# A graph layer on 100,000 nodes: scatters in lumps of four groups, an earlier first turn of the nodes, and a shared end of the normalisation

## The chip, the cores and the metric

The kernel runs on one core of a Trainium2 chip. The metric is the time of one execution on the device in microseconds (us), the median of several runs. The names of the engines in the profile are PE (TensorE), DVE (VectorE), ACT (ScalarE), POOL (GpSimd) and SP (SyncE, which only issues DMAs here).

## What is computed

One layer of message passing, then a residual and a layer normalisation without weights. There are 100,000 nodes of 128 numbers and 25,000 edges, given by `src` and `dst`, with `dst` sorted.

```python
def _L0_gnn_ref(node_features, edge_indices, ...):
    src = edge_indices[:, 0]
    dst = edge_indices[:, 1]
    edge_input = jnp.concatenate([node_features[src], node_features[dst]], axis=-1)
    h = jax.nn.relu(edge_input @ msg_w1 + msg_b1)
    message = h @ msg_w2 + msg_b2
    messages = jax.ops.segment_sum(message, dst, num_segments=node_features.shape[0])
    update_input = jnp.concatenate([node_features, messages], axis=-1)
    u = jax.nn.relu(update_input @ upd_w1 + upd_b1)
    return u @ upd_w2 + upd_b2
x = _layernorm(x + _L0_gnn_ref(x, jnp.stack([src, dst], axis=1), ...), axis=-1)
```

## The kernel before, in words

The nodes are worked through in 49 node groups of 2048 (128 partitions x 16 rows, so a tile of 1 MB), the edges in 49 edge groups of 512 (128 partitions x 4). Every node is first updated as if it had no incoming edge, normalised and stored by a plain DMA (`store`, on SP's queue). Each edge group computes the result for the nodes that its edges end in: a scan along the sorted edges sums the messages (`sum_edges`), and the last edge of a node holds the node's finished row. These rows are then scattered over the plain ones. A scatter must therefore come after the store of the node group that holds its rows.

The program has `STEPS` = 50 steps. Step t works on node group t (four quarters `turn`, `node_pre`, `node_relu`, `rows_out`, `residual`) and on edge group t - 1 (`turn` of its source and destination rows, `ends_pre`, `message`, `sum_edges`, `destination_pre`, `edge_update`); the edge group's last product and residual, and the normalisation of everything of step t, are made in step t + 1 and partly t + 2. The normalisation's 20 blocks of 128 columns are shared out by a table: ScalarE has `ACT_RUNS` (0 to 3, 4 to 5, 6 to 10, 11 to 14), VectorE has `DVE_RUNS` (15 to 17, 18 to 19); 0 to 15 are node blocks, 16 to 19 edge blocks. Each engine's order is written out by hand in its own `step` function, and they meet only at semaphores.

POOL issues all indirect DMAs, each for 128 rows (one column of indices): four for a group's source rows (`gather_src`), four for its destination rows (`gather_dst`), four to scatter a group (`scatter_group`). Its order stands at the end of its block: for g = 0 to 48 gather group g, and after g = 8, 10, ..., 48 scatter two groups, g - 8 and g - 7 (`LATE` = 7); groups 42 to 48 are scattered at the end. Gathered rows go into rings of `AHEAD` = 8 groups, so a gather waits for the group eight before it: source rows until PE has turned them, destination rows until VectorE has added them (`residual` of "edge"). Edge results lie in a ring of `EDGE_RING` = 10 groups, and that residual waits for the scatter of the group ten before. `scatter_group(g)` waits until VectorE has normalised group g, until the node store of group g + 1 has landed (L965), and for groups 47 and 48 until the last store has (L967). In front of it stands a branch on a flag (`near`) that sends a group elsewhere if its destinations lie too far on, which doesn't happen with these inputs. A few source rows and the last 40 edges are fetched and sent row by row by SP and ScalarE (`gather_by_row`, `scatter_last_rows`), which read the row numbers into registers first.

At the start ScalarE's queue loads the indices of the first `FIRST` = 2 groups directly into one-edge-per-partition form, so that POOL can begin. For the others the lists are loaded as rows, cast to float by VectorE, turned by PE (`turn_lists`) and cast back into tables by VectorE (`make_tables`). PE turns the lists first and the first node tile after them. The output bias is split into three bf16 parts, each copied four times next to each other (`b_split`, 12 small casts), and sent to three partitions.

At the end, in step 49, there are no nodes left. ScalarE normalises blocks 0 to 5 of node group 48 in the step, and blocks 6 to 14 (nine activations) after the last edge relu; SP then stores the group.

Of the kernel before, what the change touches and what calls it, by code (L numbers as in the profile page):

```python
# [22 lines left out]
EDGE_RING = 10  # L23
LATE = 7
# [3 lines left out]
FIRST = 2  # L28
# [12 lines left out]
def gnn_resnorm(nc, x, src, dst, msg_w1, msg_b1, msg_w2, msg_b2, upd_w1, upd_b1, upd_w2, upd_b2, out):  # L41
# [55 lines left out]
    with ExitStack() as ctx:  # L97
# [26 lines left out]
        b_split = sb("b_split", [1, 3, QUAD, P], BF16)  # L124
# [132 lines left out]
        def scatter_last_rows(eng, kind, first, n, done):  # L257

            eng.wait_ge(out_rows_made, 1)
            c, g = COLS - 1, GROUPS - 1  # L260
            _, index = nc.values_load_multi_w_load_instructions(
                out_rows[c % P:c % P + 1, first:first + n], engines=[kind],
                min_val=0, max_val=N - 1, skip_runtime_bounds_check_because="what lies outside of the output is skipped")
            eng.wait_ge(dve_normed, g + 2)
            eng.wait_ge(z_stored[g % RING], stored(g))
            for p, i in enumerate(index):
                eng.dma_start(out[bass.ds(i, 1), :], edge_z[first + p:first + p + 1, g % EDGE_RING, QUAD - 1, :],
                              bounds_check="skip_entire_dma").then_inc(done, 16)
# [10 lines left out]
        def _(sp):  # L279
# [98 lines left out]
            for k in range(3):  # L378
                sp.dma_start(b_parts[k:k + 1, :], b_split[:, k, :, :].rearrange("a q f -> a (q f)")).then_inc(parts_in, 16)
# [15 lines left out]
            for t in range(STEPS + 2):  # L395
                if has_nodes(t + 3):
                    load_x(t + 3)
                if (t + 1) % 2 == 0 and 2 <= t + 1 < GROUPS:
                    load_same(t + 1)
                gather_by_row(rows)  # L400
                if has_nodes(t - 2):
                    normed(t - 2)
                rows = numbers_of(t + 1)
                if has_nodes(t - 2):
                    store(t - 2)
            half = REST_ROWS // 2
            scatter_last_rows(sp, mybir.EngineType.SP, 0, half, sp_scattered)
# [6 lines left out]
        def _(pe):  # L414
# [109 lines left out]
            def step(t):  # L524
                nodes, edges = has_nodes(t), has_edges(t)
                if nodes:
                    turn(t, 0)
                if has_nodes(t - 1):
                    rows_out(t - 1, 3)
                if nodes:  # L530
                    turn(t, 1)
                if has_edges(t - 1):
                    bias_out(t - 1, "edge")
                if nodes:
                    node_pre(t, 0)
                    turn(t, 2)
                if has_edges(t - 1):
                    rows_out(t - 1, "edge", with_bias=False)
                if nodes:
                    node_pre(t, 1)  # L540
                    rows_out(t, 0)
                if t == 0:
                    fold()
                if edges:
                    turn(t, "src")
                    turn(t, "dst")
                if nodes:
                    node_pre(t, 2)
                    rows_out(t, 1)
                if edges:  # L550
                    ends_pre(t)
                if nodes:
                    turn(t, 3)
                    rows_out(t, 2)
                if edges:
                    message(t)
                if nodes:
                    node_pre(t, 3)
                if edges:
                    destination_pre(t)  # L560
# [4 lines left out]
            pe.wait_ge(ident_made, 2)  # L565
            turn_lists()
# [5 lines left out]
        def _(act):  # L572
# [62 lines left out]
            def step(t):  # L635
# [36 lines left out]
                if has_nodes(t - 1):  # L672
                    normalise(t - 1, ACT_RUNS[1])

# [10 lines left out]
            normalise(GROUPS - 1, ACT_RUNS[2])  # L685
            normalise(GROUPS - 1, ACT_RUNS[3], last=True)
            deviation(GROUPS)
            scatter_last_rows(act, mybir.EngineType.Activation, REST_ROWS // 2, REST_ROWS - REST_ROWS // 2, act_scattered)

        @block.vector  # L690
        def _(dve):
# [75 lines left out]
            def step(t):  # L767
                nodes, edges = has_nodes(t), has_edges(t)
                if nodes:
                    low_part(t, 0)  # L770
# [25 lines left out]
                else:  # L796
                    normalise_first(t - 1)
                    normalise_second(t - 1)
# [26 lines left out]
            def make_tables():  # L825
                dve.wait_ge(lists_in, 16 * 6)
                dve.tensor_copy(list_rows_f[:, 0, :, :], list_rows[:, 0, :, :]).then_inc(lists_f, 1)
                dve.tensor_copy(list_rows_f[0:REST, 1, :, :], list_rows[0:REST, 1, :, :]).then_inc(lists_f, 1)
                dve.wait_ge(lists_turned, 2)
# [67 lines left out]
            for k in range(3):  # L897
# [3 lines left out]
                for j in range(QUAD):  # L901
                    c = dve.tensor_copy(b_split[:, k, j:j + 1, :], part)
                c.then_inc(split_made, 1)
                if k < 2:
                    dve.wait_ge(split_made, k + 1)
                    dve.tensor_tensor(b_row[:, k + 1:k + 2, :], part, b_split[:, k, 0:1, :], ALU.subtract).then_inc(rest_made, 1)
            weights_low_part(0, upd1_parts, w_upd1, upd1_in, 16)
            make_tables()
# [11 lines left out]
        def _(pool):  # L920
# [114 lines left out]
            for g in range(GROUPS):  # L1035
# [3 lines left out]

                if g > LATE and (g - LATE) % 2 == 1:  # L1040
                    scatter_group(g - LATE - 1)
                    scatter_group(g - LATE)
            for g in range((GROUPS - LATE) // 2 * 2, GROUPS):
# [46 lines left out]
```

## Time and profile before

| | before |
|---|---|
| median of 3 runs | 739.03 us (738.48 to 739.15) |
| the profiled execution's own time | 740.22 us |
| its span in the trace | 738.6 us |
| granted TensorE clock, mean | 0.986 |
| PE busy | 697.9 us, 94% |
| DVE busy | 686.0 us, 93% |
| ACT busy | 652.9 us, 88% |
| POOL busy | 557.0 us, 75% |
| POOL's indirect DMAs | 383 gathers, 195 scatters |

Busy time counts the instructions of an engine, and not the time in which its queue issues, waits or branches. In the timeline a row gives the start, the length, the engine, the line in the code, the operation with output and input, and in brackets how long the engine had been idle before it, with what ended that; "issue" there means that the engine waited for nothing that the profile shows. A "q" behind an engine's name is its queue. Rows of the waits give the sum, the number and the longest.

### The profile page before, as it was taken

How to read it: one execution, taken by the hardware profiler on the slowest of the kernel's cores; microseconds unless marked ns; L12 is line 12 of the kernel's file. 1: busy time of each engine (PE TensorE's matmuls, PEld its weight loads, DVE VectorE, ACT ScalarE, POOL GpSimd, SP SyncE). 2: the span in 40 equal slices, each digit the busy share in tenths (PEclk: the TensorE clock that was granted, in tenths of full speed). 3: DMA queues.
4: the chain of work that ended last, by engine and by line, in shares of the span. 5: the costliest groups of instructions: out<-in, count | busy, mean ns of one | idle time of the engine just before them, and what ended most of it. 6: DMA issues, size and time to landing. Idle time of an engine off the chain costs nothing. (4 is left out here: it accounts for less than half of the span.)

```text
span 738.6 us, 17776 instructions
## 1 busy us (share of the span) xinstructions
PE 697.9 (94%) x4521; PEld 581.6 (79%) x4521; DVE 686.0 (93%) x1507; ACT 652.9 (88%) x1429; POOL 557.0 (75%) x589
## 2 busy tenths in 40 slices
PE   1999999999999999999999999999999999999960
PEld 1788888888888888888888888888888888888840
DVE  4799999999999999999999999999999999999961
ACT  1699999999999999999999999999999999999971
POOL 6777777777777777777777777777777777777776
PEclk9999999999999999999999999999999999999995
DMA  5755675665665665675575666576476566563332
GB/s 157 250 171 178 203 260 183 226 231 192 219 230 185 229 225 179 215 244 180 195 251 194 206 228 205 167 253 222 165 241 221 177 233 234 169 239 115 130 137 99
DMA packets 43069, 148.44 MB, mean 201 GB/s; under 512 B 15275, under 2 KB 18030, under 8 KB 30425
## 3 DMA queue, kind: packets, MB, share of 16 engines
q1 hardware_dynamic: 22323, 110.88, 41.2%
q0 software_dynamic: 18496, 36.40, 18.1%
q8 instruction: 37, 0.61, 0.3%
q14 instruction: 65, 0.53, 0.2%
q10 hardware_dynamic: 2148, 0.02, 0.2%
HBM read 84.71 MB, written 64.25 MB: 202 GB/s over the span
## 5 line engine op out<-in xcount | busy, mean ns | idle before, releaser
L611 ACT ACTIVATE node_z<-node_z,shift,scale 128x128 f32<-128x128 f32 x735 | 303.3, 489 | 0.0
L949 POOL DMA_INDIRECT out<-edge_z,out_t x195 | 190.7, 978 | 60.0 <-issue 58.6
L923 POOL DMA_INDIRECT dst_x<-in_x,dst_t x187 | 177.3, 948 | 57.1 <-issue 54.6
L923 POOL DMA_INDIRECT src_x<-in_x,src_t x180 | 171.7, 954 | 54.9 <-issue 51.9
L480 PEld LDWEIGHTS out_ps<-w_out,node_u 128*128 128x128 f32 x1568 | 206.7, 192 | 6.8 <-ACT node_u L593 0.7
L480 PE MATMUL out_ps<-w_out,node_u 128*128 128x128 f32 x1568 | 206.8, 275 | 0.1
L718 DVE BATCH_NORM_STATS2 stats<-node_z 128x6 f32<-128x256 f32 x392 | 149.8, 424 | 1.8
L697 DVE TENSOR_TENSOR node_xT<-turned_ps,node_xT 128x512 fp32r<-128x512 f32 x196 | 134.5, 686 | 9.1 <-ACT node_xT L585 2.6
L593 ACT ACTIVATE node_u<-pre_ps,b_u 128x512 f32<-128x512 f32 x196 | 133.9, 683 | 4.2 <-PE pre_ps L448 4.0
L713 DVE TENSOR_TENSOR node_z<-out_ps,node_x 128x512 f32<-128x512 f32 x196 | 133.2, 680 | 2.3 <-PE out_ps L480 2.2
L585 ACT ACTIVATE node_xT<-turned_ps 128x512 fp32r<-128x512 f32 x196 | 115.1, 587 | 7.3 <-PE turned_ps L440 7.3
L440 PE MATMUL turned_ps<-ident,node_x 128*128 128x128 f32 x784 | 118.5, 274 | 0.0
L445 PE MATMUL pre_ps<-node_xT,upd_parts 128*128 128x512 f32 x196 | 114.2, 583 | 0.0
L440 PEld LDWEIGHTS turned_ps<-ident,node_x 128*128 128x128 f32 x784 | 97.2, 142 | 16.6 <-issue 0.2
L467 PE MATMUL out_ps<-b_parts,ones 128*128 128x512 bf16 x245 | 93.9, 383 | 0.0
L448 PE MATMUL pre_ps<-node_xT,upd_parts 128*128 128x512 f32 x196 | 82.8, 422 | 0.3 <-DVE node_xT L697 0.2
L446 PE MATMUL pre_ps<-node_xT,upd_parts 128*128 128x512 f32 x196 | 77.3, 394 | 0.0
L757 DVE TENSOR_TENSOR_SCAN summed<-same,summed,edge_ps 128x512 f32<-128x512 bf16 x48 | 60.6, 1262 | 3.3 <-ACT edge_ps L622 3.3
L599 ACT ACTIVATE edge_u<-edge_pre,b_u 128x512 f32<-128x512 f32 x49 | 35.5, 725 | 29.9 <-DVE edge_pre L765 29.3
L738 DVE TENSOR_SCALAR edge_z<-edge_z,scale,shift 128x128 f32<-128x128 f32 x196 | 59.8, 358 | 0.0
L480 PE MATMUL out_ps<-w_out,edge_u 128*128 128x128 f32 x392 | 52.0, 276 | 4.0 <-ACT edge_u L599 4.0
L448 PEld LDWEIGHTS pre_ps<-node_xT,upd_parts 128*128 128x128 f32 x196 | 37.0, 189 | 23.2 <-DVE node_xT L697 16.9
(97 smaller groups left out, 968.6 us busy)
## 6 DMA issues: line engine op xcount, KB each, us to landing
node_x<-in_x SPq DMA_DIRECT2D x49, 1024.0 KB
out<-node_z SPq DMA_DIRECT2D x48, 1024.0 KB
src_x<-in_x SPq DMA_DIRECT2D x936, 0.5 KB
same<-goes_on SPq DMA_DIRECT2D x24, 256.0 KB
out<-edge_z,out_t POOLq DMA_INDIRECT x195
dst_x<-in_x,dst_t POOLq DMA_INDIRECT x187
src_x<-in_x,src_t POOLq DMA_INDIRECT x180
out<-node_z SPq DMA_DIRECT2D x1, 832.0 KB
```

The source lines that it names most:

```text
L440: c = pe.transpose(turned_ps[:, bank, j * P:(j + 1) * P], rows[:, q, first + j, :], ident[:, :])
L445: pe.matmul(to, weight[LOW], xT[:, HIGH, :], start=start, stop=False)
L448: return pe.matmul(to, weight[HIGH], xT[:, LOW, :], start=False, stop=stop)
L480: y = pe.matmul(out_ps[:, bank, j * P:(j + 1) * P], u[:, j * P:(j + 1) * P], w_out[:, :], start=False, stop=(j == QUAD - 1), skip_group_ch ...
L585: act.activation(to, turned_ps[:, place % 2, :], ACT.Copy).then_inc(turn_copied, 1)
L593: act.activation(node_u[:, k % 2, :], pre_ps[:, k % 2, :], ACT.Relu, bias=b_u[:, :]).then_inc(u_done, 1)
L611: scaled = act.activation(z, z, ACT.Identity, bias=shift[:, t % 2, b:b + 1], scale=scale[:, t % 2, b:b + 1])
L697: dve.tensor_tensor(to[:, LOW, :], turned_ps[:, place % 2, :], to[:, HIGH, :], ALU.subtract).then_inc(low_made, 1)
L713: dve.tensor_tensor(z, out_ps[:, place % 2, :].rearrange("p (j f) -> p j f", j=QUAD), rows, ALU.add).then_inc(z_done, 1)
L718: s = dve.bn_stats(stats[:, t % 2, b0 + j:b0 + j + 2, :].rearrange("p b s -> p (b s)"), z[:, j:j + 2, :].rearrange("p b f -> p f b"))
L923: pool.indirect_dma_start(to[:, j, :], None, x[:, :], bass.IndirectOffsetOnAxis(ap=index[:, c + j:c + j + 1], axis=0)).then_inc(done, 16)
L949: pool.indirect_dma_start(out[:, :], bass.IndirectOffsetOnAxis(ap=index[:, j:j + 1], axis=0), rows[:, j, :], None, bounds_check=N - 1, oob ...
```

## The change

- `EDGE_RING` 10 becomes 14, `LATE` 7 becomes 9, and the scatters are issued in lumps of `LUMP` = 4 groups, after gathers 12, 16, ..., 48; groups 40 to 48 follow at the end.
- `FIRST` 2 becomes 3: the indices of three groups are loaded directly.
- PE turns the first two quarters of node tile 0 in front of the lists, and VectorE makes the low part of the first of them between the casts of the lists and the tables.
- `b_split` holds each part once; the DMA repeats it.
- In step 49 VectorE normalises blocks 6 to 10 of node group 48, and ScalarE normalises 11 to 14 in the step instead of after the last edge relu.
- The reading of the last row numbers is split off from `scatter_last_rows`; on SP it is called in step t = 51 of its loop.

```diff
-EDGE_RING = 10
-LATE = 7
+EDGE_RING = 14
+LATE = 9
+
+LUMP = 4
...
-FIRST = 2
+FIRST = 3
...
-        b_split = sb("b_split", [1, 3, QUAD, P], BF16)
+        b_split = sb("b_split", [1, 3, P], BF16)
...
             for k in range(3):
-                sp.dma_start(b_parts[k:k + 1, :], b_split[:, k, :, :].rearrange("a q f -> a (q f)")).then_inc(parts_in, 16)
+                part = b_split[:, k, :].rearrange("a (q f) -> a q f", q=1).to_broadcast([1, QUAD, P])
+                sp.dma_start(b_parts[k:k + 1, :].rearrange("a (q f) -> a q f", q=QUAD), part).then_inc(parts_in, 16)
...
                 gather_by_row(rows)
+                if t == STEPS + 1:
+                    half = REST_ROWS // 2
+                    last_rows = last_numbers(sp, mybir.EngineType.SP, 0, half)
                 if has_nodes(t - 2):
                     normed(t - 2)
...
             def step(t):
                 nodes, edges = has_nodes(t), has_edges(t)
-                if nodes:
+
+                if nodes and t:
                     turn(t, 0)
...
             pe.wait_ge(ident_made, 2)
+            turn(0, 0)
+            turn(0, 1)
             turn_lists()
...
                 if has_nodes(t - 1):
                     normalise(t - 1, ACT_RUNS[1])
+                if t == GROUPS:
+
+                    normalise(GROUPS - 1, ACT_RUNS[3], last=True)
...
             edge_relu(GROUPS)
-            normalise(GROUPS - 1, ACT_RUNS[2])
-            normalise(GROUPS - 1, ACT_RUNS[3], last=True)
             deviation(GROUPS)
...
                     normalise_first(t - 1)
+                    normalise(t - 1, ACT_RUNS[2])
                     normalise_second(t - 1)
...
-                for j in range(QUAD):
-                    c = dve.tensor_copy(b_split[:, k, j:j + 1, :], part)
-                c.then_inc(split_made, 1)
+                dve.tensor_copy(b_split[:, k:k + 1, :], part).then_inc(split_made, 1)
...
             weights_low_part(0, upd1_parts, w_upd1, upd1_in, 16)
+            cast_lists()
+            low_part(0, 0)
             make_tables()
...
-
-                if g > LATE and (g - LATE) % 2 == 1:
-                    scatter_group(g - LATE - 1)
-                    scatter_group(g - LATE)
-            for g in range((GROUPS - LATE) // 2 * 2, GROUPS):
+                if g > LATE and (g - LATE) % LUMP == LUMP - 1:
+                    for k in range(g - LATE - LUMP + 1, g - LATE + 1):
+                        scatter_group(k)
+            for g in range((GROUPS - LATE) // LUMP * LUMP, GROUPS):
                 scatter_group(g)
```

How the instructions move shows best at two places. The first is POOL at its first scatters, which write `out`; `src_x` and `dst_x` are the gathered rows, `far` the flag, and `kept_rows` and `kept_index` belong to the branch that is not taken. Before, from the gather of group 8 to that of group 9 (the line of "..." stands for the second group's rows, which are the same as the first's):

```order
L923 DMA dst_x<-in_x,dst_t 128x128 x4
L954 TENSOR_LOAD far
L970 COMPARE_AND_BRANCH
L949 DMA out<-edge_z,out_t 100000x128 x4
L970 UNCONDITIONAL_BRANCH
L974 DMA kept_rows<-edge_z 128x512
L975 DMA kept_index<-out_t 128x4
L972 UNCONDITIONAL_BRANCH
...
L923 DMA src_x<-in_x,src_t 128x128 x4
```

And now, from the gather of group 12 to that of group 13 (three groups' rows left out):

```order
L941 DMA src_x<-in_x,src_t 128x128 x3
L941 DMA dst_x<-in_x,dst_t 128x128 x4
L972 TENSOR_LOAD far
L988 COMPARE_AND_BRANCH
L967 DMA out<-edge_z,out_t 100000x128 x4
L988 UNCONDITIONAL_BRANCH
L992 DMA kept_rows<-edge_z 128x512
L993 DMA kept_index<-out_t 128x4
L990 UNCONDITIONAL_BRANCH
...
L941 DMA src_x<-in_x,src_t 128x128 x4
```

Sixteen scatter DMAs now stand together where eight stood, with the same load and branch in front of each four.

The second place is ScalarE in its last step, from the copy of the last destination rows on. Before:

```order
L585 ACTIVATE dst_xT<-turned_ps 128x512
L611 ACTIVATE node_z<-node_z,shift,scale 128x128 x4
L618 ACTIVATE edge_h<-edge_ps,b_h 128x512
L611 ACTIVATE node_z<-node_z,shift,scale 128x128 x4
L622 ACTIVATE edge_ps<-edge_ps,b_fold 128x512
L611 ACTIVATE node_z<-node_z,shift,scale 128x128 x2
L599 ACTIVATE edge_u<-edge_pre,b_u 128x512
L611 ACTIVATE node_z<-node_z,shift,scale 128x128 x9
L605 ACTIVATE std<-stats,eps 128x4
```

Now:

```order
L597 ACTIVATE dst_xT<-turned_ps 128x512
L623 ACTIVATE node_z<-node_z,shift,scale 128x128 x4
L630 ACTIVATE edge_h<-edge_ps,b_h 128x512
L623 ACTIVATE node_z<-node_z,shift,scale 128x128 x4
L634 ACTIVATE edge_ps<-edge_ps,b_fold 128x512
L623 ACTIVATE node_z<-node_z,shift,scale 128x128 x6
L611 ACTIVATE edge_u<-edge_pre,b_u 128x512
L617 ACTIVATE std<-stats,eps 128x4
```

Of the nine activations behind the last edge relu (`edge_u`) four stand ahead of it and five have gone to VectorE.

## Rows read from the trace of the kernel before

**Rows 1.** The page, part 1: busy us, share of the span and instructions.

```profile
PE 697.9 (94%) x4521; PEld 581.6 (79%) x4521; DVE 686.0 (93%) x1507; ACT 652.9 (88%) x1429; POOL 557.0 (75%) x589
```

**Rows 2.** The waits of POOL: engine, output, line, releaser: us, times, longest.

```profile
POOL src_x L923 <- issue: 53.7, 176, 0.3
POOL src_x L923 <- PE turned_ps L440: 3.1, 10, 0.3
POOL out L949 <- DMA out<-node_z: 1.4, 3, 0.8
```

**Rows 3.** Timeline of POOL at 304 us: start, us, instruction [idle before].

```profile
303.85 1.01 POOL L949 DMA_INDIRECT out<-edge_z,out_t  x1 [0.31 <-issue]
305.16 0.99 POOL L949 DMA_INDIRECT out<-edge_z,out_t  x1 [0.30 <-issue]
306.45 0.97 POOL L949 DMA_INDIRECT out<-edge_z,out_t  x1 [0.30 <-issue]
307.73 0.97 POOL L949 DMA_INDIRECT out<-edge_z,out_t  x1 [0.30 <-issue]
...
314.11 0.99 POOL L923 DMA_INDIRECT src_x<-in_x,src_t  x1 [0.30 <-issue]
315.41 0.97 POOL L923 DMA_INDIRECT src_x<-in_x,src_t  x1 [0.30 <-issue]
316.68 0.95 POOL L923 DMA_INDIRECT src_x<-in_x,src_t  x1 [0.30 <-issue]
317.94 0.95 POOL L923 DMA_INDIRECT src_x<-in_x,src_t  x1 [0.30 <-issue]
```

**Rows 4.** Timeline of POOL and ScalarE in the first 20 us.

```profile
3.96 1.13 POOL L923 DMA_INDIRECT src_x<-in_x,src_first  x1 [1.76 <-DMA src_first<-in_src]
11.93 0.42 ACT L681 ACTIVATE upd_parts<-w_upd 128x256 fp32r<-128x256 f32 x1 [7.52 <-DMA w_upd<-in_L_gnn_upd_w]
```

**Rows 5.** The chain that ended last, at 726 us: start, us, what.

```profile
725.86 0.97 POOL out L949
726.84 0.02 POOLq L967
```

**Rows 6.** Timeline of POOL at the end.

```profile
727.66 0.97 POOL L949 DMA_INDIRECT out<-edge_z,out_t  x1 [0.83 <-DMA out<-node_z]
...
735.32 0.97 POOL L949 DMA_INDIRECT out<-edge_z,out_t  x1 [0.30 <-issue]
```

**Rows 7.** Timeline of ScalarE and VectorE at the end.

```profile
716.32 0.88 ACT L611 ACTIVATE node_z<-node_z,shift,scale 128x128 f32<-128x128 f32 x2
719.15 3.55 ACT L611 ACTIVATE node_z<-node_z,shift,scale 128x128 f32<-128x128 f32 x9
727.00 7.82 ACTq L267 DMA_DIRECT2D out<-edge_z  x20
...
716.43 1.28 DVE L757 TENSOR_TENSOR_SCAN summed<-same,summed,edge_ps 128x512 f32<-128x512 bf16 x1 [3.30 <-ACT edge_ps L622]
```

**Rows 8.** Timeline of VectorE: the edge residuals of groups 0 and 48.

```profile
46.12 0.69 DVE L713 TENSOR_TENSOR edge_z<-out_ps,dst_x 128x512 f32<-128x512 f32 x1
...
720.56 0.69 DVE L713 TENSOR_TENSOR edge_z<-out_ps,dst_x 128x512 f32<-128x512 f32 x1 [2.07 <-PE out_ps L480]
```

**Rows 9.** Timeline of PE at 16 us.

```profile
16.12 1.91 PE L440 MATMUL turned_ps<-ident,node_x 128*128 128x128 f32 x8
17.87 0.79 PE L445 MATMUL pre_ps<-node_xT,upd_parts 128*128 128x512 f32 x1
```

**Rows 10.** Timelines of POOL and VectorE: the list casts at 14 us; POOL at 723.

```profile
14.16 1.62 POOL L923 DMA_INDIRECT src_x<-in_x,src_first  x1 [0.30 <-issue]
14.36 0.34 DVE L827 CAST list_rows_f<-list_rows 128x384 f32<-128x384 int32 x1
14.63 0.34 DVE L828 CAST list_rows_f<-list_rows 68x384 f32<-68x384 int32 x1
...
723.21 1.07 POOL L949 DMA_INDIRECT out<-edge_z,out_t  x1 [0.30 <-issue]
723.34 1.11 DVE L738 TENSOR_SCALAR edge_z<-edge_z,scale,shift 128x128 f32<-128x128 f32 x4
```

More of the change, by code:

```diff
@@ L255, in scattered_to, with last_numbers @@
             return 16 * QUAD * (g // EDGE_RING + 1) - 16 * (g == GROUPS - 1)
-        def scatter_last_rows(eng, kind, first, n, done):
+        def last_numbers(eng, kind, first, n):
             eng.wait_ge(out_rows_made, 1)
-            c, g = COLS - 1, GROUPS - 1
+            c = COLS - 1
             _, index = nc.values_load_multi_w_load_instructions(
@@ L263, in scatter_last_rows @@
                 min_val=0, max_val=N - 1, skip_runtime_bounds_check_because="what lies outside of the output is skipped")
+            return index
+        def scatter_last_rows(eng, index, first, done):
+            g = GROUPS - 1
             eng.wait_ge(dve_normed, g + 2)
@@ L405, in _ @@
                     store(t - 2)
-            half = REST_ROWS // 2
-            scatter_last_rows(sp, mybir.EngineType.SP, 0, half, sp_scattered)
+            scatter_last_rows(sp, last_rows, 0, sp_scattered)
             for q in range(RING):
@@ L529, in step @@
                     rows_out(t - 1, 3)
-                if nodes:
+                if nodes and t:
                     turn(t, 1)
@@ L684, in _ @@
             edge_relu(GROUPS)
-            normalise(GROUPS - 1, ACT_RUNS[2])
-            normalise(GROUPS - 1, ACT_RUNS[3], last=True)
             deviation(GROUPS)
-            scatter_last_rows(act, mybir.EngineType.Activation, REST_ROWS // 2, REST_ROWS - REST_ROWS // 2, act_scattered)
+            last_rows = last_numbers(act, mybir.EngineType.Activation, REST_ROWS // 2, REST_ROWS - REST_ROWS // 2)
+            scatter_last_rows(act, last_rows, REST_ROWS // 2, act_scattered)
         @block.vector
@@ L768, in step @@
                 nodes, edges = has_nodes(t), has_edges(t)
-                if nodes:
+                if nodes and t:
                     low_part(t, 0)
@@ L823, in weights_low_part, with cast_lists @@
                 dve.tensor_tensor(parts[:, LOW], weights[:, :, :], parts[:, HIGH], ALU.subtract).then_inc(weights_low, 1)
-            def make_tables():
+            def cast_lists():
                 dve.wait_ge(lists_in, 16 * 6)
@@ L828, in make_tables @@
                 dve.tensor_copy(list_rows_f[0:REST, 1, :, :], list_rows[0:REST, 1, :, :]).then_inc(lists_f, 1)
+            def make_tables():
                 dve.wait_ge(lists_turned, 2)
@@ L900, in _ @@
                     dve.wait_ge(rest_made, k)
-                for j in range(QUAD):
-                    c = dve.tensor_copy(b_split[:, k, j:j + 1, :], part)
-                c.then_inc(split_made, 1)
+                dve.tensor_copy(b_split[:, k:k + 1, :], part).then_inc(split_made, 1)
                 if k < 2:
                     dve.wait_ge(split_made, k + 1)
-                    dve.tensor_tensor(b_row[:, k + 1:k + 2, :], part, b_split[:, k, 0:1, :], ALU.subtract).then_inc(rest_made, 1)
+                    dve.tensor_tensor(b_row[:, k + 1:k + 2, :], part, b_split[:, k:k + 1, :], ALU.subtract).then_inc(rest_made, 1)
             weights_low_part(0, upd1_parts, w_upd1, upd1_in, 16)
+            cast_lists()
+            low_part(0, 0)
             make_tables()
```

## The prediction

> **What bounds the kernel now.** I began with busy shares. By them PE (94%) and VectorE (93%) lead and POOL (GpSimd) follows at 75% [rows 1]. The waits of POOL say otherwise. Nearly all its idle time is "issue", never more than 0.3 us at once, in front of every one of its indirect DMAs, and where PE is named it is for the same 0.3 us; only a node store holds it longer, for 0.8 [rows 2]. So what one DMA costs POOL is its 0.95 to 0.97 us plus that 0.30: the timeline shows a gather every 1.25 us and a scatter every 1.28 us, back to back [rows 3]. There are 383 gathers and 195 scatters. 383 x 1.25 + 195 x 1.28 = 728 us; from the first gather at 3.96 us [rows 4] to the end of the last scatter at 736.29 [rows 6] there are 732.3. The 4 us between are changes from one kind to the other (2.3, part 1), single stalls (1.8, among them those below) and rounding. POOL is the bound from its first gather to the end. The last 2.3 us (736.29 to 738.6) are the landing of the last scatter and the close.
>
> At one place compute joins in. The gap before the scatter at 727.66 is 0.83 us instead of 0.30 [rows 6], and the chain of waits shows POOL's queue at L967, the wait of groups 47 and 48 on the last node store, at 726.84 [rows 5]. ScalarE ended its last normalisation at 722.7, and its single rows, which wait for the same store, go out from 727.00 on [rows 7]; so that date is the store's.
>
> **The change, part by part** (against the profiled execution: span 738.6, own time 740.22; the median of the runs, 739.03, lies 1.19 below it, and I apply the differences to the median).
>
> 1. *Lumps of four groups.* The number of DMAs does not change. What changes is how often POOL goes from gathers to scatters and back. The timeline prices a change of kind: after gathers, the first two scatter periods are 1.31 and 1.29 against 1.28 in a run; after scatters, the first two gather periods are 1.30 and 1.27 against 1.25 [rows 3]. The excess is 0.03 + 0.01 + 0.05 + 0.02 = 0.11 us for a round trip (21, 21, 20 and 20 such places, all alike). Before, lumps follow gathers 8, 10, ..., 48: 21 turns to scatters, 20 back. After, they follow 12, 16, ..., 48: 10 and 9. 11 x 0.11 = **-1.2 us**. The branch and the load of a flag at each group cost nothing visible within a pair nor in the five groups in a row at the end, so they are not in this price. Bounds: 0, if a longer lump pays the same per group; -1.4, the same means with rounding the other way.
>
> 2. *LATE 9, ring 14.* POOL now gathers earlier relative to its scatters, so it could meet compute. The tightest place is gather 12, before the first lump: its destination rows wait for the edge update of group 4. That update of group g ends at 46.12 + 0.69 + 14.05 g, since the first and the last of the 49 start at 46.12 and 720.56 [rows 8]: 103. POOL gets there at 3.96 + 100 x 1.25 + 0.9 of early stalls = 130. The slack of 27 grows later, for POOL's four groups take 60 us and compute's 56. On the other side the ring: group 14 may overwrite its buffer at 46 + 14 x 14.05 = 243, and the first lump is out by 130 + 5 + 16 x 1.28 = 155. Cost 0. In the other direction, gathers are never later than before, so compute doesn't wait either.
>
> 3. *Nodes turned before the lists, one cast for four in b_split.* PE turns the lists first, then the nodes at 16.12, and starts the first product at 17.87 [rows 9]. The lists still stand ahead of that product, so compute gains only the 1.9 us of the first eight turns, plus up to 1.3 us if the lists have landed by the time at which VectorE, without nine small casts of about 0.15 us, can turn to them. It is 2 to 3 us of compute, hidden: POOL does not wait for it. The tables are ready some 1 us later or earlier than 17.8 and are first needed at 35 (group 3) instead of 24.9; no wait is there to remove. Worth 0 on POOL.
>
> 4. *Three groups' indices.* Two more index loads on ScalarE's queue, behind the four old ones, at about 0.55 us each. The first gather waits for the first load alone, ScalarE's first work waits until 11.93 anyway [rows 4]. Cost 0; lower bound 0, upper bound 0.5, one such issue, if the first loads are held up by them.
>
> 5. *The last nodes.* ScalarE's last nine activations (3.55 us from 719.15) leave the end: five go to VectorE, which was idle 3.3 us before 716.43, and four move in front of the last edge relu [rows 7]. The last of them then ends near 716.3 + 0.9 + 1.65 = 718.9 instead of 722.7, and with the 2 to 3 us of part 3 near 716.5. The store lands some 4 us after that, at 721 (723 without part 3). POOL would reach group 47 at 727.14 - 1.2 = 725.9, and needs the wait passed 0.8 us earlier, at 725.1. So the wait of 0.83 shrinks to 0.30: **-0.5 us**. Everything else that the store came sooner for (single rows of SP and ScalarE, from 727.00 to 734.8) ends some 5 us earlier and under POOL's last scatters. What is late next is POOL alone.
>
> 6. *SP's numbers ahead of time.* In the code they are loaded at step 51, where no node group is left to wait for or to store, so the load stands where it stood. 0.
>
> 7. *VectorE in POOL's way.* The gather at 14.16 took 1.62 instead of 0.95 while VectorE cast the lists (14.36 to 14.97) [rows 10], and of the 245 scalings of VectorE a few met a start of a POOL instruction, as at 723.21, which took 1.07 [rows 10]. There are five such, of 0.05 to 0.10 us, and no other outlier between 17 and 725. The casts now run 0 to 1.4 us earlier and may meet another gather or a gap: between -0.7 and +0.3; I take 0, since the same two casts must still run beside a POOL that never rests. The five added scalings: 0 to +0.5 (5 x 0.10), near 0, for 245 of them cost 0.4 together.
> By a rule of the Trainium skill (SBUF — State Buffer, "Who interferes with whom"), a copy, cast or tensor_scalar of VectorE in a two-port mode shuts GpSimd out for the whole instruction; of the casts the trace agrees, of the scalings only rarely. It is a rival below.
>
> Sum: -1.2 - 0.5 = -1.7 us (-1.75 unrounded): span 736.85, and 739.03 - 1.75 = **737.3 us**. No change is what lies within 0.2% (1.5 us), about what a measurement of this kernel can tell; so the forecast is just beyond that line.
>
> **Rivals.**
> - *Only one of the two terms comes.* If a longer lump pays per group, what is left is 0.5 (738.5); if the gap at 727.66 is the price of the code for the last groups and no wait, it is 1.2 (737.8). For: both are small and each was inferred from few places. Against: within pairs no group start shows an excess, and the chain names the store. Chance 0.22.
> - *The five new scalings shut POOL out.* They follow each other at 0.26 us (1.11 us for four, less the overlap), at a time when POOL has no slack: 5 x 0.26 = 1.3 us more, 738.6. This is what the rule of part 7 would give. Against: 245 of them cost 0.4 in all. Chance 0.05.
> - *The casts miss POOL.* The stall of 0.67 us at 14.16 goes as well: 736.6. For: VectorE reaches the casts at another point of POOL's period, and of 578 POOL DMAs only five met a scaling. Against: POOL is at work in 3 of 4 parts of the time, and a cast is longer. Chance 0.20.
> - *Compute was the bound after all.* Then the end moves by what compute gains, 3.5 + 2 to 3 us: 733. For: the busy shares [rows 1]. Against: POOL would have to stand still for compute somewhere, and does so once, for 0.5 us. Chance 0.03.
> - *Slower: long lumps choke.* Never before did 16 scatters follow each other under full traffic; 8 did, and the 35 at the end run mostly beside a thin stream. If from the third group on each start of a group held POOL as the one gap of 0.5 us does, ten lumps would cost 2 x 10 x 0.5 = 10 us: 747. It decides for slower from 0.16 us per such group. Against: 42 to 46 in a row show nothing. Chance 0.05.
>
> **How the numbers follow.** The forecast itself has 0.45, 736.9 to 737.8 with the scatter of the runs shown (738.48 to 739.15). With the casts missed, the low end is 736.6 less half that scatter and some more: 735.9. The high end takes in the rival with one term: 738.8. That leaves out compute as the bound, the choked lumps and a little of either tail. Faster by over 0.2% (below 737.55): two thirds of the forecast (0.30), the missed casts (0.20), compute (0.03) and the one-term case where the runs scatter low (0.04): 0.57. Slower: the choked lumps, with 0.01 for a bad sample: 0.06. Same: the rest, 0.37.
>
> **What would show it.** Right: POOL's first gather still at 3.96; 10 places with a period of 1.31 after gathers instead of 21; no POOL wait longer than 0.35 in the middle; the last node store landed near 721 and the scatter of group 47 after a gap of 0.30; single rows of SP and ScalarE over by 730; last scatter ending near 734.5. Wrong: a POOL wait on VectorE or PE (part 2), excesses at each group of a lump (part 1), a first gather after 4.5 (part 4), or a gather in the first 20 us that takes 2 us (part 7).

## The result and the profile after

The changed kernel takes 737.77 us in the median of 15 runs (737.03 to 738.2), the kernel before 738.96 us (738.23 to 740.56, 15 runs): a ratio of 0.9983, with a 95% interval of 0.9976 to 0.999. That is 1.2 us less where 1.75 were forecast, and within the 0.2% that were named as no change, if barely. The two profiled executions differ by more, 738.6 against 735.6 us of span; why a pair of traces shows 3 us and the medians 1.2 is worked out below.

Busy us, share of the span and instructions of each engine after; nothing moves that would explain the difference (PE's smaller count is of records that the trace lacks):

```profile
PE 695.6 (95%) x4440; PEld 582.2 (79%) x4521; DVE 686.1 (93%) x1503; ACT 650.9 (88%) x1424; POOL 554.1 (75%) x589
```

The waits of POOL after (engine, output, line, releaser: us, times, longest), to set beside [rows 2]:

```profile
POOL src_x L941 <- issue: 55.5, 182, 0.3
POOL src_x L941 <- PE turned_ps L449: 1.2, 4, 0.3
POOL out L967 <- DMA out<-node_z: 0.6, 2, 0.3
```

The wait of 0.8 us is gone, and nothing has come in its place: POOL, which now gathers earlier, is not stopped by a ring anywhere. The margin is small, though. The queues of POOL and SP pass the wait for the last store at 722.80, where they passed it at 726.81 before; POOL's next scatter follows such a wait by 0.85 us (726.81 to 727.66), and so needed it by 723.5. The end of POOL's timeline, to set beside [rows 5, 6]; group 47 begins at 724.33, group 48's last scatter at 731.97:

```profile
723.05 0.97 POOL L967 DMA_INDIRECT out<-edge_z,out_t  x1 [0.30 <-DMA out<-node_z]
724.33 0.97 POOL L967 DMA_INDIRECT out<-edge_z,out_t  x1 [0.31 <-issue]
...
731.97 0.97 POOL L967 DMA_INDIRECT out<-edge_z,out_t  x1 [0.30 <-issue]
```

ScalarE and VectorE at the end, to set beside [rows 7]:

```profile
716.38 2.40 ACT L623 ACTIVATE node_z<-node_z,shift,scale 128x128 f32<-128x128 f32 x6
724.25 7.83 ACTq L273 DMA_DIRECT2D out<-edge_z  x20
...
712.61 1.37 DVE L752 TENSOR_SCALAR node_z<-node_z,scale,shift 128x128 f32<-128x128 f32 x5
```

ScalarE's last normalisation ends at 718.78 in place of 722.7, and the store is issued right behind it. The single rows now wait for VectorE's last edge scaling (until 724.09) and no longer for the store. The start, to set beside [rows 9, 10], with PE first, then POOL and VectorE:

```profile
11.29 1.94 PE L449 MATMUL turned_ps<-ident,node_x 128*128 128x128 f32 x8 [4.99 <-DMA node_x<-in_x]
15.50 0.48 PE L519 MATMUL edge_ps<-ident,list_rows_f 128*128 128x128 f32 x1 [2.27 <-DVE list_rows_f L844]
16.50 0.78 PE L454 MATMUL pre_ps<-node_xT,upd_parts 128*128 128x512 f32 x1
...
14.32 0.94 POOL L941 DMA_INDIRECT src_x<-in_x,src_first  x1 [0.30 <-issue]
14.62 0.36 DVE L843 CAST list_rows_f<-list_rows 128x384 f32<-128x384 int32 x1 [1.89 <-DMA list_rows<-dst_pad]
```

The nodes are turned 4.8 us earlier, but the first product only 1.4 us, since the lists stand ahead of it, and they have landed only at 14.6 (over all the traces their casts begin between 13.6 and 15.2). By the first edge update 0.6 us of that is left in this pair (45.52 against 46.12), and by the last one nothing (720.7 against 720.6). And the POOL DMA at 14.32 is not longer for the cast beside it, where the one of [rows 10] took 1.62 us; e7 and the part on the prediction come back to this.

From the first gather to the start of the last scatter POOL took 731.36 us before and 727.83 after. Of the 3.53 us less, the changes of kind give 1.1 (2.25 to 1.13 over a plain run's periods, counted over all of them), the wait before group 47 0.52, and the stall at 14.16 0.68. The remaining 1.2 us is spread over all the DMAs: inside a run a gather follows the last every 1.252 us before and every 1.249 after, a scatter every 1.277 and 1.276. No edit did that. The traces of e1, e2 and e3, which are variants of the kernel before, have 1.249 to 1.250 for gathers, and e11, a variant of the changed kernel, has 1.252. So the profiled execution of before was one with a slightly slower POOL throughout, and a pair of traces can differ by 1 us for this alone.

### The profile page after: what moved, and what is told of

Read it like the earlier page. It is cut to its first block and busy times, and to the rows that moved or that the text cites. A ratio compares the mean times of both kernels' runs of the same rounds, so it can differ in the third digit from the quotient of the medians.

```text
span 735.6 us, 17686 instructions
## 1 busy us (share of the span) xinstructions
PE 695.6 (95%) x4440; PEld 582.2 (79%) x4521; DVE 686.1 (93%) x1503; ACT 650.9 (88%) x1424; POOL 554.1 (75%) x589
## 5 line engine op out<-in xcount | busy, mean ns | idle before, releaser
L941 POOL DMA_INDIRECT dst_x<-in_x,dst_t x183 | 173.0, 945 | 55.8 <-issue 54.0
L941 POOL DMA_INDIRECT src_x<-in_x,src_t x176 | 167.0, 949 | 53.7 <-issue 52.5
L476 PE MATMUL out_ps<-b_parts,ones 128*128 128x512 bf16 x164 | 63.1, 385 | 0.0
```

The source lines that it names most:

```text
L941: pool.indirect_dma_start(to[:, j, :], None, x[:, :], bass.IndirectOffsetOnAxis(ap=index[:, c + j:c + j + 1], axis=0)).then_inc(done, 16)
```

## The experiments

The theory to test: POOL is the bound; each round trip between gathers and scatters costs 0.11 us; the shared end takes the wait before group 47 away; the start does nothing. Its rivals: what costs is not the change of kind; the gap is no wait; compute is the bound. Medians are given against the kernel before on the same chip (738.66 us for e1 to e4, 739.13 for e5 to e8, 739.34 for e9 to e11, 738.77 for e12). The ratios with their 95% intervals follow the means of the runs and not the medians; they reach about 0.001 to either side, 0.7 us.

**e1: the lumps alone** (on the kernel before).

```diff
-EDGE_RING = 10
-LATE = 7
+EDGE_RING = 14
+LATE = 9
+LUMP = 4
...
+                if g > LATE and (g - LATE) % LUMP == LUMP - 1:
+                    for k in range(g - LATE - LUMP + 1, g - LATE + 1):
+                        scatter_group(k)
```

> The kernel before with the lumps of four alone (LATE 9, ring 14). Theory 1 (POOL is the bound, each round trip between gathers and scatters costs 0.11 us): 11 round trips fewer, -1.2 us up to the wait on the last store. But the store still lands at about 727, so the gap before group 47 grows by what POOL arrives earlier, and the end stays: 0 to -0.2 us against before. Rival (the gap of 0.5 us before group 47 is no wait): -1.2 us, the gap stays at 0.8. Rival (compute is the bound): 0, with a POOL wait in the middle.

738.12 us (737.27 to 740.59, 12 runs), ratio 0.9994 (0.9984 to 1.0004): no gain clear of the noise. POOL's timeline at group 47, and below it ScalarE's queue:

```profile
723.04 0.97 POOL L950 DMA_INDIRECT out<-edge_z,out_t  x1 [0.30 <-issue]
725.63 0.97 POOL L950 DMA_INDIRECT out<-edge_z,out_t  x1 [1.62 <-issue]
...
733.29 0.97 POOL L950 DMA_INDIRECT out<-edge_z,out_t  x1 [0.30 <-issue]
...
724.79 7.83 ACTq L268 DMA_DIRECT2D out<-edge_z  x20
```

POOL came to group 47 early and stood still for 1.3 us more than the usual 0.30. The releaser is not named here, but the single rows, which wait for the same store, leave at 724.79, 0.84 us before POOL goes on, just as it was 0.66 in the kernel before. So the gap is a wait, it grows when POOL gains, and it takes the gain back. The rival of the gap without a wait falls.

**e2: the shared end alone** (on the kernel before).

```diff
+                if t == GROUPS:
+                    normalise(GROUPS - 1, ACT_RUNS[3], last=True)
...
-            normalise(GROUPS - 1, ACT_RUNS[2])
-            normalise(GROUPS - 1, ACT_RUNS[3], last=True)
...
                     normalise_first(t - 1)
+                    normalise(t - 1, ACT_RUNS[2])
```

> The kernel before with the shared end of the normalisation alone. Theory 1: the last store lands some 3 us earlier, the gap before group 47 shrinks from 0.8 to 0.3, -0.5 us. Rival (no wait): 0, gap stays. Rival (compute is the bound): -3 us.

738.53 us (738.15 to 739.03, 11 runs), ratio 0.9995 (0.9987 to 1.0004); no gap before group 47 in the trace. The median hardly moves, though the expected 0.5 us lies inside the interval too. What moves is the upper edge: none of 11 runs is above 739.1, while the kernel before has runs up to 740.6.

**e3: the start alone** (on the kernel before): three groups' indices, the nodes in front of the lists, one copy in `b_split`, and the split-off reading of the last row numbers.

```diff
-FIRST = 2
+FIRST = 3
...
+            turn(0, 0)
+            turn(0, 1)
             turn_lists()
```

> The kernel before with the start alone (three groups' indices, nodes in front of the lists, one cast per part of the bias). Theory 1: compute starts 0.6 us earlier as in the trace after, POOL keeps its rate: 0 us, except that POOL's 0.67 us stall beside the list casts may be gone, as it was in the trace after, of which at most the whole counts if the store is also on time: 0 to -0.6. Rival (the first gather is held up by the index loads): +0.2 us, first gather at 4.14 as after.

738.68 us (738.47 to 740.73, 11 runs), ratio 1.0 (0.9992 to 1.0009). No effect; the first gather starts at 3.99. Over all traces it starts between 3.82 and 3.96 with two groups' loads (3 traces) and between 3.85 and 4.14 with three (11 traces): at most 0.1 us on average.

**e4: lumps of one group** (on the changed kernel).

```diff
-LUMP = 4
+LUMP = 1
...
-                if g > LATE and (g - LATE) % LUMP == LUMP - 1:
+                if g >= LATE and (g - LATE) % LUMP == LUMP - 1:
```

> The changed kernel with lumps of one group: 40 turns to scatters and 39 back less the last ones, 30 round trips more than with lumps of four. Theory 1: 30 x 0.11 = +3.3 us against the changed kernel, so +2.1 against before. Rival (what costs is the length of a lump or the number of groups, not the change of kind): 0 against the changed kernel, -1.2 against before.

741.43 us (740.6 to 741.67, 6 runs), ratio 1.0031 (1.0019 to 1.0043): 2.8 us above the kernel before, 4.0 with the gain of the change added, where 3.3 were expected; 0.13 us a round trip. The trace shows the same four periods as [rows 3], now 40 times: after gathers 1.31 and 1.29, after scatters 1.30 and 1.27. One such place: from the first row to the third 1.31 and 1.29, and 1.30 from the fifth to the sixth:

```profile
299.29 1.00 POOL L967 DMA_INDIRECT out<-edge_z,out_t  x1 [0.30 <-issue]
300.60 0.99 POOL L967 DMA_INDIRECT out<-edge_z,out_t  x1 [0.30 <-issue]
301.89 0.97 POOL L967 DMA_INDIRECT out<-edge_z,out_t  x1 [0.30 <-issue]
303.17 0.97 POOL L967 DMA_INDIRECT out<-edge_z,out_t  x1 [0.30 <-issue]
304.44 0.99 POOL L941 DMA_INDIRECT src_x<-in_x,src_t  x1 [0.31 <-issue]
305.74 0.97 POOL L941 DMA_INDIRECT src_x<-in_x,src_t  x1 [0.30 <-issue]
```

The number of POOL's instructions is the same; only their order differs. So the price belongs to the change of kind, and the rival of the lump's length falls.

**e5: the changed kernel without the shared end** (the second diff of e2 undone).

> The changed kernel without the shared end of the normalisation. Theory 1, sharpened by the first runs: POOL comes to group 47 some 1.7 us earlier than with pairs, compute's end falls anywhere in 2 to 3 us from one execution to the next, so the store holds POOL in most executions, by 0 to 2 us: +0.3 to +0.7 us against the changed kernel, a gap above 0.5 us before group 47. Rival (the shared end is hidden): 0.

739.97 us (738.17 to 740.81, 11 runs), ratio 1.0008 (0.9999 to 1.0017). More than expected: 0.8 us above the kernel before in place of 1.2 below. Its profiled execution, the fastest of them, has a wait of 0.78 us beyond the usual gap. Seven of its 11 runs lie above 739.5. Without the shared end 3 of 12 runs of e1, 3 of 11 of e3 and 15 of 97 of the kernel before lie there too; with it none of 58 (the changed kernel, e2, e8, e9, e12), whose slowest is 739.03. In e1 the three runs above 739.6 had a mean granted clock of 0.983 to 0.985, the others 0.986 to 0.988; in e5 the seven late ones had 0.983 to 0.986, the others 0.988. With the shared end a low clock costs nothing that shows: e2 has 738.15 and 738.77 us at 0.984, e12 737.29 at 0.981. The reading is that compute's end varies by up to 2.5 us between executions (the last edge update starts at 720.7 in the trace after, at 718.4 in e4 and 718.2 in e9, where PE and VectorE run the same instructions; at 720.6 before and 718.5 in e1), and whenever it is late the last store holds POOL. The late executions themselves were not traced, so for them this is inferred. And e1, which has the same lumps and the same end as e5 and ran on another chip, had far fewer of them, so how many a sample holds decides its median, and the 0.8 us are not a fixed price.

**e6: six gathers fewer.** Column 3 of the source rows of six groups is not gathered, so these edges compute on rows left in the ring.

```diff
-        return g in BY_ROW and what == "src" or g == GROUPS - 1
+        return (g in BY_ROW or g in LEFT_OUT) and what == "src" or g == GROUPS - 1
...
+LEFT_OUT = (9, 15, 21, 27, 33, 39)
```

> The changed kernel with six of POOL's gathers left out (column 3 of the source rows of groups 9, 15, 21, 27, 33 and 39, so these edges use rows left in the ring; their sums are computed from other data). Theory 1 with the last store and the single rows right behind POOL: POOL is 7.5 us earlier at group 47 and waits there, and the end moves by 0.3 to 1 us alone. Rival A (POOL is the only bound and the rest has room): -7.5 us. Rival B (compute bounds the whole loop): 0 and no wait before group 47.

736.39 us (733.79 to 736.63, 6 runs), ratio 0.9954 (0.9942 to 0.9967): 1.7 us in the median below e8, which runs as the changed kernel does, and 2 by the ratios, which one run of 733.79 pulls down. POOL's timeline:

```profile
710.46 0.98 POOL L968 DMA_INDIRECT out<-edge_z,out_t  x1 [0.30 <-issue]
717.16 0.97 POOL L968 DMA_INDIRECT out<-edge_z,out_t  x1 [5.72 <-issue]
...
720.98 0.97 POOL L968 DMA_INDIRECT out<-edge_z,out_t  x1 [0.30 <-issue]
723.63 0.97 POOL L968 DMA_INDIRECT out<-edge_z,out_t  x1 [1.68 <-issue]
```

POOL now waits before group 46 (5.4 us more than usual) and before group 47 (1.4). In both places its queue stands at the wait for a node store, of group 47 until 715.45 and of group 48 until 722.61, some 4 us after SP issued it. Of 7.5 us taken from POOL it gives 6.8 back in these two places, and its last scatter starts 0.67 us earlier than in the trace after, which is the margin of 0.7 that the last store had there. So POOL was the bound, since the end moved at all, and compute with its last stores is 0.7 us behind it in the pair of traces and 1.5 to 2 in the medians: both of the expectation's rivals fall, and its 0.3 to 1 us fit the traces and were too small for the medians.

**e7: two more copies on VectorE**, at the start of 11 steps.

```diff
+                if t % 4 == 0 and 4 <= t <= 44:
+                    dve.tensor_copy(copied[:, 0, :, :], list_rows_f[:, 0, :, :])
+                    dve.tensor_copy(copied[0:REST, 1, :, :], list_rows_f[0:REST, 1, :, :])
```

> The changed kernel with two more copies of the lists on VectorE (128x384 and 68x384, float to float, results not used) at the start of 11 steps. Theory A (a copy blocks POOL for as long as it runs, whenever it meets a DMA): nearly all 11 places show a POOL period longer by 0.3 to 0.7 us, 3 to 7 us in all. Theory B (only a narrow part of a POOL DMA can be hit, as in the first 20 us of the runs so far, where the excess was 0, 0.1, 0.2 or 0.67): fewer than half of the places, 0.1 to 0.2 us each, under 2 us in all.

One execution, 743.39 us. Of the 11 places one shows a longer POOL period, 1.36 us; the other ten have 1.24 to 1.27. That one place, POOL first, then VectorE; and behind it one with the offset of [rows 10] (a copy 0.19 us into a POOL DMA):

```profile
641.08 1.06 POOL L945 DMA_INDIRECT src_x<-in_x,src_t  x1 [0.30 <-issue]
640.98 0.35 DVE L785 COPY copied<-list_rows_f 128x384 f32<-128x384 f32 x1
641.24 0.35 DVE L786 COPY copied<-list_rows_f 68x384 f32<-68x384 f32 x1
...
184.87 0.94 POOL L945 DMA_INDIRECT src_x<-in_x,src_t  x1 [0.30 <-issue]
185.06 0.35 DVE L785 COPY copied<-list_rows_f 128x384 f32<-128x384 f32 x1
185.32 0.35 DVE L786 COPY copied<-list_rows_f 68x384 f32<-68x384 f32 x1
```

Theory A falls, and B holds, with less than it allowed: 0.1 us in all. What sets the one place apart is that there a copy was already running when POOL's DMA started, and had 0.25 us left; in the ten others none was running when a DMA started, or it had at most 0.15 us left.

So does this explain the stall of [rows 10]? The nearest case is in e1, whose casts of the lists begin 0.21 us into POOL's DMA at 14.03, as before they did at 14.16 (0.20), and whose period there is 1.26 us. Casts at that offset do not stall POOL by themselves. But the two places differ in what ran before the casts. The kernel before, then e1, then e9, where a cast was running when the DMA started:

```profile
14.02 0.41 DVE L823 TENSOR_TENSOR upd_parts<-w_upd,upd_parts 128x256 fp32r<-128x256 f32 x1
14.16 1.62 POOL L923 DMA_INDIRECT src_x<-in_x,src_first  x1 [0.30 <-issue]
...
13.76 0.40 DVE L824 TENSOR_TENSOR upd_parts<-w_upd,upd_parts 128x256 fp32r<-128x256 f32 x1
14.03 0.95 POOL L924 DMA_INDIRECT src_x<-in_x,src_first  x1 [0.30 <-issue]
14.24 0.36 DVE L828 CAST list_rows_f<-list_rows 128x384 f32<-128x384 int32 x1
...
14.00 0.36 DVE L843 CAST list_rows_f<-list_rows 128x384 f32<-128x384 int32 x1 [1.38 <-DMA list_rows<-dst_pad]
14.07 1.11 POOL L941 DMA_INDIRECT src_x<-in_x,src_first  x1 [0.30 <-issue]
```

When POOL's DMA started, VectorE's subtraction of two tiles had 0.26 us to run before and 0.13 in e1. The part on the prediction takes this up. The time of e7 went elsewhere: with VectorE's extra work compute ended later, and POOL waited 4.3 us longer than usual before group 46 and 1.3 before group 47.

**e8: the first product ahead of the lists.**

```diff
                     node_pre(t, 0)
+                    if t == 0:
+                        turn_lists()
...
-            cast_lists()
             low_part(0, 0)
+            low_part(0, 1)
+            cast_lists()
```

> The changed kernel with the first product ahead of the lists on PE, and both low parts ahead of the casts on VectorE. If the lists in front of the product are what ate the head start (0.6 us in place of 2 to 3), the edge update of group 0 starts near 43 in place of 45.5, and the last store lands 2 to 3 us earlier. Theory 1: the end moves by 0 to -0.3 us, POOL being the bound. Rival (compute bounds): -2.5 us.

738.10 us (737.53 to 738.44, 11 runs), ratio 0.9984 (0.9975 to 0.9993), the changed kernel's own. The first product starts at 12.90 in place of 16.50, the edge update of group 0 at 43.29 in place of 45.52, and ScalarE ends its last nodes at 715.3 in place of 718.78 (e4 and e9, which have the old order, end at 716.5 and 716.3). Compute is ahead, and the end stays. With the shared end in place, compute is hidden.

**e9: lumps of eight** (`LUMP = 8` on the changed kernel).

> The changed kernel with lumps of eight groups (after gathers 16, 24, 32, 40, 48): 5 turns to scatters and 4 back in place of 10 and 9. Theory 1 (0.12 to 0.15 us a round trip, from lumps of one, two and four): 5 fewer, -0.6 to -0.75 us against the changed kernel for POOL. But part of it is lost where the last store or the single rows (over at 732.1 plus their landing) end last: -0.2 to -0.6. Rival (a long lump chokes): slower than the changed kernel, with POOL periods above 1.4 us inside a lump.

738.02 us (737.44 to 738.34, 11 runs), ratio 0.9982 (0.9973 to 0.9991), as the changed kernel. Lumps of 32 scatters have no period above 1.36 us, and the 67 scatters in a row at the end one of 1.43: long lumps don't choke. Nor is the expected gain seen, which an interval of 0.7 us to either side could hide; the trace has the five round trips fewer, but 1.9 us in single stalls of over 0.04 us where the trace after had 0.7. All but the one on the first gather fall where an instruction of VectorE was running as POOL's DMA started.

**e10: one more column by row**, and **e11**, the same with the product first and lumps of eight.

```diff
-BY_ROW_STEPS = (24, 20, 24, 20, 20, 20)
+BY_ROW_STEPS = (26, 26, 26, 26, 24)
```

> The changed kernel with one more group's fourth source column fetched row by row by SP (eight groups, five steps of 26, 26, 26, 26, 24 each, in place of seven). POOL issues one gather less. Theory 1: -1.25 us for POOL, and -0.5 to -1.2 for the end, as the store and the single rows are right behind. Rival (compute bounds): 0. Rival (SP falls behind with 26 rows a step): a node load comes late, PE waits, slower.

> The changed kernel with the product first, lumps of eight, and five steps by row: what POOL saves (-1.25 and -0.6) and what compute needs for it (the store 2 to 3 us earlier). If POOL and compute are both at the end, as e6 says, the two parts together bring all of POOL's saving: -1.7 to -2.2 us against the changed kernel, where each alone brings less.

832.29 us (831.25 to 834.69, 5 runs) and 833.19 us (830.48 to 833.81, 5 runs). SP's queue in e10:

```profile
76.02 0.70 SPq L291 DMA_DIRECT2D node_x<-in_x  x1
76.77 2.11 SPq L298 DMA_DIRECT2D same<-goes_on  x1
79.07 12.73 SPq L324 DMA_DIRECT2D src_x<-in_x  x26
93.60 0.38 SPq L314 DMA_DIRECT2D out<-node_z  x1
94.03 0.52 SPq L291 DMA_DIRECT2D node_x<-in_x  x1
```

This step of SP takes 18 us (76.02 to 94.03); over all 40 steps with 24 or 26 rows SP is busy without a break for 16.5 us a step in the mean, against compute's 14.1, and node loads and stores come late: VectorE waits 76 us for stores. Two things grew: the row loads, 10.6 to 12.7 us for 26 where 24 took 9.7 to 11.1 in the trace after, and in two steps of five the reading of the row numbers into registers ahead of them (L317), 5.4 to 6.0 us where it was never above 1.8 in the trace after. The rival named for SP was the right one, and far larger than it sounded. To give POOL's rows to SP in steps of 26 is no way out; e11 says nothing of its own question.

**e12: lumps of eight and the product first**, SP as it was.

> The changed kernel with lumps of eight and the product first, SP as in the changed kernel. Theory 1: POOL saves 5 round trips, 0.6 us, and compute is 2 us ahead, so that no execution waits for the last store: -0.4 to -0.7 us against the changed kernel, or a ratio near 0.9975 to before. Rival (what lumps of eight save is lost in single stalls, as in e9): the same as the changed kernel, 0.9983.

737.10 us (736.76 to 737.61, 10 runs), ratio 0.9977 (0.9967 to 0.9986): the fastest version that computes everything, 1.7 us below the kernel before. The interval reaches over the changed kernel's 0.9983, so that it beats that one is not shown.

## Why the prediction came out as it did

1. **The bound.** Right. POOL is busy back to back from the first gather to the last scatter; e4 moves the end by changing nothing but POOL's order, and e8, which puts compute ahead, leaves it where it is. It is the bound by little: e6 shows compute's last stores 0.7 to 2 us behind.
2. **The lumps, -1.2 us.** The price is right: the traces give 0.11 to 0.12 us a round trip in the four periods, and the medians of e4 0.13. Alone the lumps give 0.5 us in the median and nothing clear of the noise (e1), since POOL then meets the last store.
3. **Ring and LATE, no cost; SP's numbers, nothing.** Right; no wait in the middle in any trace but e10's and e11's. SP still reads its last row numbers right behind the last store (from 719.19 after, 723.11 before). The index loads cost nothing either (e3), and the first gather starts within 0.2 us of where it did.
4. **The start: 2 to 3 us of compute, hidden.** Hidden it is, but its size was too large: 1.4 us at the first product, and at the first edge update 0.6 in the profiled pair and 1.1 on average (45.4 to 46.1 in three traces with the old start, 43.9 to 45.5 in eight with the new one). The step counted the eight turns as gained in full, while the product still had to wait until the lists had landed. With the product ahead of the lists it is at 42.5 to 44.1 in three traces (e8, e11, e12), 2.4 us earlier in the mean: the 2 to 3 us.
5. **The last nodes, -0.5 us.** The mechanism is right, the size is that of one execution, and this is the term of the sum that came out too large. The sum for the last store counted on the head start of step 4, which had gone by then: ScalarE ended at 718.78 and not near 716.5, the store had landed at 722.80 and not near 721 (the step itself says 723 without the head start), the single rows left until 732.1 and not 730. It was still in time for POOL. Where the end is not shared, the wait before group 47 is 0 (e3), 0.5 (before), 0.8 (e5) or 1.3 us (e1), by how late compute is and how early POOL. A single trace can't price that: alone the edit is worth 0.1 us in the median (e2), together with the lumps up to 1.9 (e5 against e8 on the same chip, where e8 has the product first as well), in a sample of e5 in which most executions were late. The lumps' saving can reach the end only where the last store is out of the way, so the two edits together can be worth more than the sum of the parts. Of this e5 against e8 is the one difference clear of the noise; e1 and e2 alone are not.
6. **VectorE in POOL's way.** The reading of [rows 10] was too simple. That a cast runs beside a POOL DMA costs nothing by itself (e1, e7). What counts is what VectorE is running when the DMA starts. In 324 places of the 14 traces that was a scaling, copy or cast with 0.14 to 0.25 us left, and in 320 of them the DMA took longer by what was left less 0.13 us: 0.07 with 0.20 left, 0.11 with 0.24. Where 0.13 us or less was left (390 places) nothing to speak of was added, nor where the instruction had only just begun and had more left (286 places, but for four, of which e7's and e9's above are two). A subtraction of two tiles like the one at 14.02 does the same, 0.13 us with 0.25 left (e3 at 21.84). By this the stall of [rows 10] would be 0.13 us for the subtraction; it was 0.68, and the second of the two casts behind it ended 0.81 us after the DMA's start, again 0.13 more. So the likely reading is that the subtraction held POOL up and the casts, right behind it, kept it out; with one such place in all the traces this is inferred, and no run repeats it. The rule of the Trainium skill (SBUF — State Buffer, "Who interferes with whom"), by which a copy, cast or tensor_scalar in a two-port mode and GpSimd shut each other out, whoever is first, for the whole instruction, is thus borne out in part: POOL was held for less than what was left of the instruction, and not at all where that had only just begun. The reverse is seen as well: casts and copies that begin 0.57 to 0.71 us into a POOL DMA last 0.41 to 0.55 us in place of 0.34 (14.90 in the trace after, 0.55 us). The rival of the missed casts named the right loss for the profiled pair, 0.68 us, for a reason that was half of it: what has to be missed is the start of a POOL DMA by what comes in front of the casts. A gain of the median by it is not to be expected, as no other trace has this stall.
7. **The sum.** 1.75 us against 1.2 measured. The lumps' 1.2 are the size of the whole measured gain, and the 0.5 for the store did not come on top of it in the median. The profiled execution of before was, at 740.22 us, among its slowest, with a stall of 0.68 us, a wait of 0.52 for the store and a POOL slower by about 1 us over all its DMAs; the wait was priced on it and applied to a median that had less to lose.

## What to carry to other kernels

Add the gap in front of each instruction to its length before ranking engines: here 75% busy was the bound and 95% was not. Price an edit at the end of a kernel only after asking which of two chains arrives last there and by how much that varies between executions; a saving on one of two chains that arrive together is worth nothing until the other one is moved too. And before a stall is put down to what ran beside it, look for the same coincidence elsewhere in the trace, and for what was already running when the stalled instruction started.

## What the runs showed of the hardware

- Indirect DMAs on POOL cost 0.94 to 0.95 us (gather) and 0.97 us (scatter) plus a constant 0.30 us. Each change from one kind to the other adds 0.04 to 0.07 us over the next two, 0.12 us a round trip.
- A VectorE scaling, copy or cast that was running when a POOL DMA started, with 0.14 to 0.25 us left, made the DMA longer by what was left less 0.13 us (320 of 324 places, 0.01 to 0.12 us); with 0.13 us or less left it cost nothing.
- From one execution to another POOL's plain gather period was 1.249 to 1.252 us, about 1 us over the whole kernel.
- With the same instructions on PE and VectorE, the last edge update started at 720.7, 718.4 and 718.2 us in three executions, with mean granted clocks of 0.988, 0.986 and 0.989.
- SP needed 8.1 to 9.5 us to issue 20 row loads with a register address, and 10.6 to 12.7 us for 26; reading 26 row numbers into registers took it 5.4 to 6.0 us in 16 of 32 steps, about 2 in the others.
